# Layer 0 attention: dividing the probabilities before they are turned, in place of scaling the product

### What is the reference?

```python
# layer 0 attention: x (2, 1024, 256); 4 groups of 4 query heads, each group sharing one key and value head of 128
s = jnp.einsum('bghid,bgjd->bghij', q * qk_mult, k * qk_mult)
s = s - INF_APPROX * (i < j)               # causal mask, T = 1024
p = jax.nn.softmax(s, axis=-1)             # exp(s - max) / row sum
o = jnp.einsum('bghij,bgjd->bghid', p, v)
r = jnp.einsum('bghid,ghdm->bim', o, w_ao)
# around it: layer norm with modulation, gate, residual; then a feed-forward layer,
# and layer 1 with an attention of 16 heads and 64 experts
```

### Which lines change?

In layer 0 only, each head's exponentials are multiplied in place by the reciprocal of their row sum before they are turned: heads 0 and 2 on ScalarE (a Copy with a scale per row), heads 1 and 3 on VectorE, which also makes all four reciprocals, one head at a time. `with_quotients` places these steps (Q, and q for the next group's first tile) in the two engines' lists. The first turn of a row tile waits for the quotients (`pnA`, `pnV`) instead of the exponentials. Layer 0's R step is left out on TensorE and ScalarE, and VectorE copies `OTp` to `OTs` there without multiplying. Layer 1 is as before, apart from its semaphore counts.

```diff
--- before.py
+++ after.py
@@ -135,6 +135,26 @@
+def with_quotients(steps, odd):
...
+    order, held = [], ("S", 0, HG - 1, 0)
+    for step in steps:
+        if held and (step[0] in "SN" and step[2] == 0 or step[0] in "TR" and (step[1] == held[1] and held[0] == "S")):
+            order += [("Q",) + held[1:]] if odd else []
+            held = None
+        order.append(step)
+        if step[0] in "SN":
+            if not odd and step[2] % 2:
+                order.append(("Q" if step[0] == "S" else "q", step[1], step[2] - 1, 0))
+            if odd and held:
+                order.append(("Q" if held[0] == "S" else "q",) + held[1:])
+            held = step
+    return order
...
 def copies_first(steps, odd):
@@ -157,7 +177,8 @@
 STEPS = [attention_steps(n // (B * G), None if n == NG - 1 else (n + 1) // (B * G), len(side_of(n))) for n in range(NG)]
-ACT_STEPS, DVE_STEPS = ([copies_first(steps, odd) for steps in STEPS] for odd in (0, 1))
+ACT_STEPS, DVE_STEPS = ([with_quotients(copies_first(steps, odd), odd) for steps in STEPS] for odd in (0, 1))
+QUOTIENTS = (True, False)
 NS = HG * TT
@@ -327,7 +348,7 @@
         names = ["wos", "proj", "pc", "ropem", "qk", "scores", "nmax", "exp", "turn", "ptA", "ptV", "av", "rinv", "rt",
-                 "rs", "ot", "op", "xadd", "wq"]
+                 "rs", "ot", "op", "pnA", "pnV", "xadd", "wq"]
         s = {k: sem(k + "_attention") for k in names}
...
         s_hrow, s_hp = sem("h_rows_made"), sem("h_row_parts")
@@ -580,11 +601,13 @@
                             mark, batch = {"turn": "Xh", "mul": "Xu", "keys": "Xc", "val": "Xv"}[what], (n // G - 1) % 2
+                        if kind == "R" and QUOTIENTS[L]:
+                            continue
                         if kind in "ROPX":
...
                             elif user[0] == "R":
-                                pe.wait_ge(s["rs"], n * TT + (user[1] + 1))
+                                pe.wait_ge(s["rs"], (n - B * G) * TT + (user[1] + 1))
                             elif user[0] == "P":
...
                             elif user[0] == "Xh":
@@ -621,7 +644,10 @@
                         elif kind == "T":
-                            if j == 0:
+                            if j == 0 and QUOTIENTS[L]:
+                                pe.wait_ge(s["pnA"], (n * TT + i) * 2 + 2)
+                                pe.wait_ge(s["pnV"], (n * TT + i) * 2 + 2)
+                            elif j == 0:
                                 pe.wait_ge(s["exp"], n * NS + (HG * i + HG + 2))
...
                                 pe.wait_ge(s["ptV" if c % 2 else "ptA"], n * (TURNS // 2) + c // 2)
@@ -649,7 +675,7 @@
                         elif kind == "R":
-                            pe.wait_ge(s["rinv"], n * TT + (i + 1))
+                            pe.wait_ge(s["rinv"], (n + B * G) * TT + (i + 1))
                             if L == 0:
...
                                     last_ = tr(mis[:, h * P:(h + 1) * P], rinv[:, i % 2, h:h + 1].to_broadcast([P, P]), ident[:])
@@ -824,6 +850,12 @@
                        bias=nmax[:, c % 2:c % 2 + 1], accum_out=rsum[:, i % 2, j:j + 1]).then_inc(s["exp"], 1)
...
+                def quotient(n, i, h):
+                    if QUOTIENTS[n // (B * G)]:
+                        act.wait_ge(s["rinv"], (n * TT + i) * 2 + h // 2 + 1)
+                        p = Pr[:, i % 2, h, 0:(i + 1) * P]
+                        af(p, p, ACT.Copy, scale=rinv[:, i % 2, h:h + 1]).then_inc(s["pnA"], 1)
...
                     act.wait_ge(s["proj"], done + 1)
@@ -904,8 +936,10 @@
                             af(PT[L][c % len(PT[L])], ptp[0][:, :], ACT.Copy).then_inc(s["ptA"], 1)
-                        elif kind == "R":
-                            act.wait_ge(s["rt"], n * TT + (i + 1))
+                        elif kind in "Qq":
+                            quotient(n + (kind == "q"), i, j)
+                        elif kind == "R" and not QUOTIENTS[L]:
+                            act.wait_ge(s["rt"], (n - B * G) * TT + (i + 1))
                             w = HG * P if L == 0 else 2 * P
@@ -951,6 +985,8 @@
                     exponent(0, 0, h, h)
+                    if h % 2:
+                        quotient(0, 0, h - 1)
                 for n in range(NG):
@@ -1076,6 +1112,17 @@
                                             ALU.add, ALU.min, nmax[:, c % 2:c % 2 + 1]).then_inc(s["nmax"], 1)
...
+                def quotient(n, i, h):
+                    if not QUOTIENTS[n // (B * G)]:
+                        return
+                    v.wait_ge(s["exp"], n * NS + (HG * i + h + 3))
+                    if h % 2 == 0:
+                        ve.reciprocal(rinv[:, i % 2, h:h + 1], rsum[:, i % 2, h:h + 1]).then_inc(s["rinv"], 1)
+                    else:
+                        p = Pr[:, i % 2, h, 0:(i + 1) * P]
+                        link(ve.reciprocal(rinv[:, i % 2, h:h + 1], rsum[:, i % 2, h:h + 1]))
+                        ve.tensor_scalar(p, p, rinv[:, i % 2, h:h + 1], None, ALU.mult).then_inc(s["pnV"], 1)
@@ -1174,7 +1221,7 @@
                         elif kind == "T":
-                            if j == 0:
+                            if j == 0 and not QUOTIENTS[L]:
                                 v.wait_ge(s["exp"], n * NS + (HG * i + HG + 2))
...
                                     ve.reciprocal(rinv[:, i % 2, :], rsum[:, i % 2, :]).then_inc(s["rinv"], 1)
@@ -1185,9 +1232,15 @@
                                 ve.tensor_copy(PT[L][c % len(PT[L])], ptp[1][:, :]).then_inc(s["ptV"], 1)
+                        elif kind in "Qq":
+                            quotient(n + (kind == "q"), i, j)
+                        elif kind == "R" and QUOTIENTS[L]:
+                            v.wait_ge(s["av"], n * TT + (i + 1))
+                            w = HG * P if L == 0 else 2 * P
+                            ve.tensor_copy(OTs[:, 0:w], OTp[:, 0:w]).then_inc(s["ot"], 1)
                         elif kind == "R":
                             v.wait_ge(s["av"], n * TT + (i + 1))
-                            v.wait_ge(s["rs"], n * TT + (i + 1))
+                            v.wait_ge(s["rs"], (n - B * G) * TT + (i + 1))
                             w = HG * P if L == 0 else 2 * P
...
                         elif kind == "O":
@@ -1217,6 +1270,8 @@
                     maximum(0, 0, h)
+                    if h:
+                        quotient(0, 0, h - 1)
...
                     group(n)
```

### What did one profiled run look like?

The page is one execution under the profiler, slowest core; times in us unless marked ns, Lnnn a source line. Parts: engine busy times, 40 slices in busy tenths (PEclk is TensorE's granted clock), DMA queues, the critical chain, the costliest instruction groups (busy, mean ns, idle before and its releaser), DMA issues.

```text
span 2142.5 us, 27141 instructions
## 1 busy us (share of the span) xinstructions
PE 1981.7 (92%) x9498; PEld 1248.6 (58%) x9498; DVE 1036.6 (48%) x2595; ACT 924.4 (43%) x2180; POOL 958.5 (45%) x777
## 2 busy tenths in 40 slices
PE   7899999999999999999999898899999998689994
PEld 4555555555565555556555455555555555668883
DVE  4343335434343543434455655555555555844445
ACT  3443434344344444434455445445454544423331
POOL 1434344453524435363434344434544340667772
PEclk9999999999999999999999999999999998999997
DMA  6300001000000000000000000000000000358996
GB/s 236 118 1 1 23 0 28 0 23 1 22 1 1 23 1 23 1 1 20 4 1 1 0 1 1 1 1 1 1 1 1 1 15 19 108 150 234 241 236 163
DMA packets 51059, 91.21 MB, mean 43 GB/s; under 512 B 9968, under 2 KB 36592, under 8 KB 50416
## 3 DMA queue, kind: packets, MB, share of 16 engines
q1 hardware_dynamic: 38640, 72.72, 10.2%
q0 software_dynamic: 12288, 16.79, 4.3%
HBM read 72.32 MB, written 17.17 MB: 42 GB/s over the span
## 4 chain that ended last, share of the span: by engine, by line
PE 83%; DVE 10%; ACT 4%; issue 2%; DMA 1%; DVEq 0%; SPq 0%; ACTq 0%
PE sco L539 22%; PE ps L643 11%; PE ps L629 11%; PE ps L666 7%; PE ps L647 6%; PE ps L523 6%; PE sco L768 4%; PE ps L525 3%; PE sco L786 2%; PE ps L655 1%; PE ps L775 1%; PE ps L776 1%; DVE rtv L1077 1%; PE ps L562 1%; DVE Ss L1077 1%
## 5 line engine op out<-in xcount | busy, mean ns | idle before, releaser
L1384 POOL TENSOR_TENSOR rtv<-big,att 128x512 f32<-128x512 f32 (+1 forms) x135 | 171.4, 1270 | 814.0 <-ACT big L831 810.3
L629 PEld LDWEIGHTS ps<-ident,big 128*128 128x128 f32 x2304 | 274.1, 141 | 192.8 <-issue 143.8
L629 PE MATMUL ps<-ident,big 128*128 128x128 f32 x2304 | 327.4, 275 | 23.3 <-ACT big L825 7.2
L825 ACT ACTIVATE big<-rtv,nmax 128x128 f32<-128x128 f32 (+7 forms) x256 | 198.1, 774 | 304.4 <-DVE nmax L1077 304.1
L1187 DVE COPY PTs<-ps 128x512 f32<-128x512 f32 x216 | 148.7, 688 | 353.5 <-PE ps L629 353.1
L643 PE MATMUL ps<-PTs,vbig 128*128 128x512 f32 x576 | 296.2, 596 | 9.7 <-DVE PTs L1187 8.7
L539 PE MATMUL sco<-hT,big 128*128 128x512 f32 (+3 forms) x768 | 295.5, 503 | 0.4 <-DVE nmax L1077 0.2
L825 ACT ACTIVATE big<-Ss,nmax 128x128 f32<-128x128 f32 (+7 forms) x256 | 197.8, 773 | 139.2 <-DVE nmax L1077 138.3
L1077 DVE CUSTOM_DVE_ANT_0 rtv<-sco,rtv 128x128 f32<-128x128 f32 (+7 forms) x256 | 193.1, 754 | 122.3 <-PE sco L539 118.2
L1077 DVE CUSTOM_DVE_ANT_0 Ss<-sco,rtv 128x128 f32<-128x128 f32 (+7 forms) x256 | 192.1, 750 | 75.5 <-PE sco L539 62.5
L666 PE MATMUL ps<-att,OTs 128*128 128x256 f32 x768 | 189.2, 382 | 14.1 <-DVE OTs L1192 12.0
(11 more groups left out here) (231 smaller groups left out, 2755.0 us busy)
## 6 DMA issues: line engine op xcount, KB each, us to landing
att<-in_we SPq DMA_DIRECT2D x64, 496.0 KB, 4.0
att<-in_wq SPq DMA_DIRECT2D x8, 640.0 KB, 4.0
routed_sum<-rinvw SPq DMA_DIRECT2D x2, 2176.0 KB, 11.9
att<-in_wo SPq DMA_DIRECT2D x8, 512.0 KB, 4.9
vbig<-routed_sum SPq DMA_DIRECT2D x8, 512.0 KB, 8.0
att<-in_we SPq DMA_DIRECT2D x64, 48.0 KB, 4.5
X<-in_x SPq DMA_DIRECT2D x2, 1024.0 KB, 14.9
att<-in_rope SPq DMA_DIRECT2D x2, 1024.0 KB, 7.0
```

The lines of the kernel that those rows point to most:

```text
L629: last_ = tr(ptp[c % 2][:, h * P:(h + 1) * P], Pr[:, i % 2, h, j * P:(j + 1) * P], ident[:])
L825: af(Pr[:, i % 2, j, 0:(i + 1) * P], Ss[c % 2][:, 0:(i + 1) * P], ACT.Exp, scale=-1.0, bias=nmax[:, c % 2:c % 2 + 1], accum_out=rsum[:, i ...
L1384: gp.tensor_tensor(r[lo:P, 0, :], q[lo:P], rope[lo:P, 0, w], ALU.mult).then_inc(s["ropem"], 1)
```

### How long did it take before?

| what | value |
|---|---|
| median of 3 runs | 2144.69 us |
| profiled execution | 2144.34 us, span 2142.5 us |
| TensorE matmul, weight load | 1981.7 us (92%), 1248.6 us (58%) |
| VectorE, ScalarE, GpSimd | 1036.6 us (48%), 924.4 us (43%), 958.5 us (45%) |
| TensorE busy in 240 to 440, 440 to 640, 640 to 840 us | 193.18, 193.70, 188.35 of 200 us |
| chain that ended last, by engine | PE 83%, DVE 10%, ACT 4% |
| granted clock over the run | 0.983 |

### Faster or slower?

The edit hardly moved the run time (-0.23%).

After the change the kernel takes 2142.43 us (median of 12 runs, 2136.79 to 2144.07), beside 2146.02 us for the kernel before (12 runs, 2143.48 to 2148.4). The ratio on record is 0.9977, 95% interval 0.997 to 0.9985: 0.23% faster. The two medians differ by 3.6 us, which is 0.17%. The forecast was 2141 us in a range of 2122 to 2161.

What follows compares the result with a forecast made beforehand. TensorE was taken to bound layer 0, busy 96% of the time and working in order. The terms summed to 2144.7 - 38 + 35 = 2142 us, taken as 2141, with 8 in 10 between 2122 and 2161.

Steps and rivals of the forecast that it cites:

- the gain is over 0.2%: Whole kernel: faster by over 0.2%, chance 0.47; within 0.2% had 0.22 and slower 0.31.
- The gain: TensorE, layer 0: removing the reciprocals' turns saves 64 x 0.43 = 27.5 us plus about 11 us of waits; 38 us.
- The wait of the first turn: Row tile's first turn waits for VectorE's last quotient, behind the previous product's copy; tiles 7, 0, 1, 2; 22 us.
- The exposed copy at the last product: Tiles 4 to 7: removed turns hid the 0.59 us copy between last turn and last product; 32 x 0.3 = 10 us.
- The delay of other copies: Layer 0: the divisions delay other copies; 3 us.
- The rival of the prediction: ScalarE and VectorE divisions hold back copies between turns and products, further 0.3 us on 64 tiles; 2160 us; slower: 0.31.

### Why was the prediction right in its time and wrong in a step?

**The main cause.** Taking layer 0's turned reciprocals out is worth 34 us: with the divisions left out as well the kernel took 2110.9 us, against 2144.6 before. The divisions put in their place give 29 us of it back. 24 us of that comes from the two that follow the last exponentials of a row tile (heads 2 and 3), since TensorE's first turn of the tile needs them: the kernel took 2135.0 us with only those two, and 2117.6 us with only those of heads 0 and 1. What remains is a gain of 0.2%. The forecast of 2141 us was met within 2 us; whether the gain is over 0.2%, to which it gave the largest chance, the interval of 0.15 to 0.3% leaves open.

**The gain, forecast as 27.5 us of work and 11 us of waits: held.** The waits were 16 of 0.85 us, 13.6 us, at the row tiles where a projection stands ahead of the removed turns. The forecast net of the exposed copies was 38 - 10 = 28 us; measured were 34.

**The wait of the first turn, forecast as 22 us: near in size, wrong in mechanism.** The prediction had VectorE's last division late because it stands behind the copy of the previous product. With the division moved ahead of that copy the kernel took 2145.0 us (ratio 1.0002) and TensorE's wait at row tile 7 stayed at 1.86 us. What makes it late is the last exponential. In the trace after the change it ends at 308.88 us, then ScalarE's division of head 2 ends at 309.92 and VectorE's of head 3 at 309.86, and the first turn starts at 310.01. I had followed one engine's list and not the other input of the division. With ScalarE's divisions left out, 14.1 us of the 17.4 us of waits ahead of the turns stayed, all for VectorE's.

The prediction had the wait in row tiles 7, 0, 1 and 2 of each group and none in 3 to 6, and for the most part that is so. Worked out from the starts in the two traces, less the matmuls' time at full clock, TensorE loses 2.0 us or more ahead of the first turn of tile 7 in five of the eight groups (0.8 before); in the other three other work stands between and it loses 0.4 us or nothing. At tile 1 it loses 0.6 us, at tile 2 0.4 and at tile 0 0.3, once 0.9 (nothing before at all three). At tiles 3 to 6 it loses nothing but in five cases, 2.8 us together. Over all 64 row tiles that is 24.6 us, against 3.8 before: 21 us more. The forecast came to its 22 us by other numbers: 1.7 us in each tile 7, though its own terms (the copy's start, the copy, a reciprocal and a division, less the product and the two scores that TensorE does meanwhile) give 1.07 + 0.69 + 0.17 + 0.7 - 0.86 - 0.43 = 1.3; and 0.5, 0.4 and 0.1 us for tiles 0 to 2, which it did not work out. The runs price the wait lower than the trace: 29 us for all divisions, less 12 for VectorE's load alone, is 17 us. So the close total of this term is partly luck too.

**The exposed copy at the last product, forecast as 32 x 0.3 = 10 us: real, about 8 us.** The removed turns filled the time in which a turned copy was made for the last product of a row tile; without them TensorE meets that copy. After the change, a row tile's end on TensorE (each product is recorded as two MATMULs):

```profile
506.67 0.60 PE L655 MATMUL ps<-ident,big 128*128 128x128 f32 x4
507.11 2.03 PE L669 MATMUL ps<-PTs,vbig 128*128 128x512 f32 x4
508.97 1.02 PE L560 MATMUL sco<-rtv,big 128*128 128x512 f32 x2
```

The two products take 1.86 us where two undisturbed ones take 1.72 (2 x 0.86): 0.14 us here, and about 5 us in all such short gaps. Where a product waits longer for its copy, the removed turn had hidden a part of that too: with the divisions left out, TensorE's waits for VectorE's copies were 11.3 us, against 8.7 before.

**The delay of other copies, forecast as 3 us: too small.** VectorE's divisions alone, written to an unused tile so that nobody waits for them, cost 12 us (2123.1 against 2110.9). The rival of the prediction, that divisions hold back the copies of the turned probabilities, was therefore partly true: TensorE's waits for those copies were 17.1 us in that kernel, against 12.2 without divisions. It was expected to reach 2160 us and did not. In sum, the forecast had a gain of 28 us net of the exposed copies and costs of 22 + 3 = 25; measured were 34 and 29. Both were too small by about as much, so the close agreement in time is partly luck.

**The clock.** Some of the longer waits are followed by a stretch at a lower granted clock. Windows of 5 us of TensorE: length, busy, granted clock, DMA share, GB/s. First the kernel before, then after:

```profile
305.00:310.00 5.00, 4.40 (x27) 1.00 0.00 0
310.00:315.00 5.00, 5.00 (x21) 1.00 0.00 0
```

```profile
305.00:310.00 5.00, 3.15 (x13) 1.00 0.00 0
310.00:315.00 5.00, 4.99 (x18) 0.66 0.02 5
```

Summing (1 - granted clock) x 5 us over such windows from 60 to 1055 us gives 2.9 us lost before, 16.1 after, and 5.2 without divisions. So in this profiled execution up to 11 of the microseconds that the divisions cost in layer 0 were lost as clock behind waits. It does not happen after each: further waits of 1.86 us, as long as the one that ended at 310.01, ended at 435.4, 550.1 and 1041.1 us and were followed by a full clock. After the change:

```profile
762.59 2.08 PE L669 MATMUL ps<-PTs,vbig 128*128 128x512 f32 x2 [3.38 <-DVE PTs L1234]
764.46 1.06 PE L655 MATMUL ps<-ident,big 128*128 128x128 f32 x4
```

The product behind this wait took 1.87 us from start to start, where one takes 0.86 us elsewhere; the granted clock was 0.62 from 760 to 765 us and 0.69 from 765 to 770. The Trainium skill, "TensorE: Matmul & The Clock Gate", section "What's actually happening", says that the default state is throttled and activity releases the throttle, at either 1.2 or 2.4 GHz. The trace agrees: the two times are a little over a factor of two apart.

The clock also shows in the runs. Over a whole execution the granted clock was 0.983 in the middle of 20 runs of the kernel before (0.981 to 0.986), and 0.980 in most of the changed kernel. The three runs of the changed kernel with 0.981 to 0.983 took 2136.8 to 2137.8 us, the nine with 0.979 or 0.980 took 2141.2 to 2144.1. A difference of 0.003 is about 6 us of 2142 (an estimate), more than the 3.6 us between the medians. How much of the difference in the medians is clock stays open: no run here held it fixed.

### What carries over to other kernels?

When a scaling moves from the end of a chain to its middle, ask whether it lands behind the last input of the stage that bounds the kernel: the same work cost 6 us on the heads that are ready early and 24 us on the heads that are ready last. A dependent step's start is the latest of all its inputs, so look up the end of each in the trace, not only the queue that the step stands in. An instruction that merely fills a gap, like the removed turn between the last turn and the last product, also hides a latency, and that comes back when it goes.

### What did the runs show of the hardware that was not expected?

After the change, VectorE's division of 1024 columns took 0.75 us at 309.11 us, where GpSimd was idle, and 1.57 us next to GpSimd's operations. The timeline after the change:

```profile
303.17 1.26 POOL L1443 TENSOR_TENSOR rtv<-big,att 64x512 f32<-64x512 f32 x1
...
303.41 1.57 DVE L1125 TENSOR_SCALAR big<-big,rinv 128x1024 f32<-128x1024 f32 x1
...
304.51 1.60 POOL L1445 TENSOR_TENSOR big<-rtv 128x512 f32<-128x512 f32 x1
```

GpSimd's operation behind it took 1.60 us instead of its usual 1.27. Over layer 0 the 768-column divisions took longer on average (1247 ns) than those of 1024 (1186 ns):

```profile
L1125 DVE TENSOR_SCALAR big<-big,rinv 128x768 f32<-128x768 f32 x16 | 19.9, 1247 | 0.6
...
L1125 DVE TENSOR_SCALAR big<-big,rinv 128x1024 f32<-128x1024 f32 x16 | 19.0, 1186 | 0.6
```

So the time depends on what it meets, not on its size alone. The Trainium skill, "SBUF — State Buffer", section "SBUF: two separate sides", describes the port pair that VectorE and GpSimd share as an exclusive lock rather than a split of bandwidth: of a GpSimd operation and a VectorE operation in a two-port performance mode or with two SBUF inputs, the one that starts first has the pair for its whole length. Whether this division ran in such a mode no run shows. The trace agrees only in part: VectorE's division lasts until 304.98, 0.55 us beyond the end (304.43) of the GpSimd operation that had started first. But a division of 768 columns that began at 504.68, 0.02 us ahead of a GpSimd operation, took 1.70 us, and that operation its usual 1.26. The forecast's estimate of up to 0.7 us for a division, read from one VectorE instruction of 1024 columns in the trace before (0.685 us), was right only where GpSimd was idle; the mean over all 126 recorded divisions, from 128 to 1024 columns, is 0.78 us. How much of the 12 us of VectorE's load is this meeting with GpSimd was not tried.
